# Embedding rows picked by one-hot matmuls: slabs of 512 samples, ids compared from PSUM, one operand buffer

## The diff under test

The picks go by slabs of 512 samples (4 slabs of 4 tiles) in place of units of 256. One comparison now covers two chunks of a table for 512 samples; it reads the ids from a PSUM bank (`idb`, two of them), to which ScalarE copies them as float32, and the row numbers from SBUF. A pick matmul is 512 columns wide and fills the one `pick` bank; there were two. `zturn` is gone: the packed pairs are transposed into the `layer` bank. `eT` has one buffer, and the dot products of tile n stand behind the last bankful of the same tile. All picks of the first slab come ahead of tile 1, and the counts of later ones are set by the table `PICKS`; tiles 12 to 15 have none.

```diff
@@ -3,8 +3,10 @@
 SAMPLES, DIM, FEATURES, DENSE = 2048, 128, 27, 16
 TILE = 128
 TILES = SAMPLES // TILE
-UNIT_TILES = 2
-UNIT = UNIT_TILES * TILE
+SLAB_TILES = 4
+SLAB = SLAB_TILES * TILE
+SLABS = SAMPLES // SLAB
+UNIT = 2 * TILE
 UNITS = SAMPLES // UNIT
 GROUPS, GROUP = 4, 32
 HALF = GROUP // 2
@@ -20,14 +22,18 @@
 ALL = sum(CHUNKS)
 
 
-BUNCHES = 2
-BUNCH = max(CHUNKS) // BUNCHES
-PER_TILE = NP * BUNCHES // UNIT_TILES
-EARLY = NP // 2 * BUNCHES
-BEFORE_DOTS = 4
+
+BUNCH = 2
+SLAB_BUNCHES = ALL // BUNCH
+PICKS = {0: (0, 0, 0, 0, 0, 4), 1: (3, 3, 3, 2, 2, 0), 2: (3, 3, 3, 2, 2, 0), 3: (3, 3, 2, 2, 2, 0)}
+for tile in range(SLAB_TILES, TILES - SLAB_TILES):
+    PICKS[tile] = (3 if tile % 2 else 2, 2, 2, 2, 2, 0)
+for tile in range(TILES - SLAB_TILES, TILES):
+    PICKS[tile] = (0, 0, 0, 0, 0, 0)
 RING = 3
-ID_SLOTS = 4
+ID_SLOTS = 2
 RAW = 4
+TURN_EARLY = 6
 
 SHIFTS = (FEATURES - 1) // 2
 WRAPPED = FEATURES + SHIFTS
...
-        ids_of = sb("ids_of", [128, ID_SLOTS, UNIT], I32)
+        ids_of = sb("ids_of", [128, ID_SLOTS, SLAB], I32)
...
-        onehot = sb("onehot", [128, RING, BUNCH, UNIT], F32R)
-        pickedT = sb("pickedT", [128, 2, NP, UNIT])
-        eT = sb("eT", [128, 2, TILE, FEATURES])
+        onehot = sb("onehot", [128, RING, BUNCH, SLAB], F32R)
+        pickedT = sb("pickedT", [128, 2, NP, SLAB])
+        eT = sb("eT", [128, TILE, FEATURES])
...
-        pick = [pb(f"pick{k}") for k in range(2)]
+        idb = [pb(f"idb{k}") for k in range(2)]
+        pick = pb("pick")
         layer = pb("layer")
-        zturn = pb("zturn")
...
@@ -137,25 +144,27 @@
         layer_filled, layer_copied = sem("layer_filled"), sem("layer_copied")
         y_stored, table_in = [sem(f"y_stored{k}") for k in range(2)], sem("table_in")
 
-        raw_halves = [pickedT[:, 1, :, :].rearrange("p f b -> p (f b)"), eT[:, 1, :, :].rearrange("p b f -> p (b f)")]
+        raw = pickedT[:, 1, :, :].rearrange("p f b -> p (f b)")
 
         def raw_of(k):
 
-            half, at = raw_halves[k % RAW // 2], k % 2 * max(CHUNKS) * DIM
-            return half[:, at:at + CHUNKS[k] * DIM]
+            at = k % RAW * max(CHUNKS) * DIM
+            return raw[:, at:at + CHUNKS[k] * DIM]
...
         def chunks_of(k):
             return slice(FIRST[k] * DIM, (FIRST[k] + CHUNKS[k]) * DIM)
 
+        FEATURE_OF = [k for k in range(NP) for _ in range(CHUNKS[k] // BUNCH)]
+
         def bunch(i):
 
-            u, k, part = i // (NP * BUNCHES), i // BUNCHES % NP, i % BUNCHES
-            n = CHUNKS[k] // BUNCHES
-            return u, k, range(FIRST[k] + part * n, FIRST[k] + (part + 1) * n)
-
-        def trip_of_unit(u):
-
-            return u if u < WHOLE else len(TRIPS) - 1
+            s, c = i // SLAB_BUNCHES, i % SLAB_BUNCHES * BUNCH
+            return s, FEATURE_OF[i % SLAB_BUNCHES], range(c, c + BUNCH)
+
+        def bunches_to(i):
+
+            s, k = i // NP, i % NP
+            return s * SLAB_BUNCHES + FIRST[k] // BUNCH
...
@@ -164,10 +173,16 @@
         def layer_place(trip, m):
 
             t0, t1 = TRIPS[trip]
-            bank = layer if trip < WHOLE else [layer, pick[0], pick[1]][(MLP * (trip - WHOLE) + m) % 3]
+            bank = layer if trip < WHOLE else [layer, pick, idb[0], idb[1]][(MLP * (trip - WHOLE) + m) % 4]
             return bank, (t1 - t0) * TILE
 
-        BUNCHES_IN_ALL = UNITS * NP * BUNCHES
+        def results_before(n):
+
+            if n == TILES - 1:
+                return MLP * (WHOLE + 1)
+            return max(0, MLP * ((n + 1) // 2 - 1) + (0 if n % 2 else H1C))
+
+        BUNCHES_IN_ALL = SLABS * SLAB_BUNCHES
...
@@ -258,36 +274,41 @@
                 nc.scalar.copy(hi[:, chunks_of(k)], raw_of(k)).then_inc(hi_split, 1)
 
             def copy_turned(n, j):
-                if j == 0 and n >= 2:
-                    act.wait_ge(dots_filled, 2 * (n - 1))
-                if j == 0 and n == 1:
-                    act.wait_ge(lo_split, NP)
+                if j == 0 and n >= 1:
+                    act.wait_ge(dots_filled, 2 * n)
                 act.wait_ge(turned_filled, NB * n + j + 1)
                 a, fs = j * PER_BANK, len(BANKFULS[j])
-                nc.scalar.copy(eT[:, n % 2, :, a:a + fs],
+                nc.scalar.copy(eT[:, :, a:a + fs],
                                turned[(NB * n + j) % 2][:, 0:fs * TILE].rearrange("p (f b) -> p b f", f=fs))\
                   .then_inc(turned_copied, 1)
 
+            def copy_ids(i):
+                if i < SLABS * NP:
+                    act.wait_ge(ids_loaded[i % ID_SLOTS], 16 * (i // ID_SLOTS + 1))
+                    if i >= 2:
+                        act.wait_ge(onehot_ready, bunches_to(i - 1))
+                    nc.scalar.copy(idb[i % 2][:, :], ids_of[:, i % ID_SLOTS, :]).then_inc(ids_copied, 1)
+
             picks_seen = [0]
 
             def copy_picks(count):
                 for i in range(picks_seen[0], picks_seen[0] + count):
-                    u, k, _ = bunch(i)
-                    if i % BUNCHES == BUNCHES - 1:
-                        if u >= 2 and k == 0:
-                            act.wait_ge(picked_placed, UNIT_TILES * (u - 1))
+                    s, k, chunks = bunch(i)
+                    if chunks.stop == FIRST[k] + CHUNKS[k]:
+                        copy_ids(s * NP + k + 2)
+                        if s >= 2 and k == 0:
+                            act.wait_ge(picked_placed, SLAB_TILES * (s - 1))
                         act.wait_ge(onehot_used, i + 1)
-                        nc.scalar.copy(pickedT[:, u % 2, k, :], pick[(u * NP + k) % 2][:, 0:UNIT])\
-                          .then_inc(pick_copied, 1)
+                        nc.scalar.copy(pickedT[:, s % 2, k, :], pick[:, :]).then_inc(pick_copied, 1)
                 picks_seen[0] += count
 
             def place_picked(n):
-                u, t = n // UNIT_TILES, n % UNIT_TILES
-                if n >= 2:
-                    act.wait_ge(dots_filled, 2 * (n - 1))
-                act.wait_ge(pick_copied, NP * (u + 1))
-                nc.scalar.copy(eT[:, n % 2, :, NG:FEATURES],
-                               pickedT[:, u % 2, :, t * TILE:(t + 1) * TILE].rearrange("p f b -> p b f"))\
+                s, t = n // SLAB_TILES, n % SLAB_TILES
+                if n >= 1:
+                    act.wait_ge(dots_filled, 2 * n)
+                act.wait_ge(pick_copied, NP * (s + 1))
+                nc.scalar.copy(eT[:, :, NG:FEATURES],
+                               pickedT[:, s % 2, :, t * TILE:(t + 1) * TILE].rearrange("p f b -> p b f"))\
                   .then_inc(picked_placed, 1)
...
@@ -324,68 +345,52 @@
 
             act.wait_ge(dots_cleared, 1)
...
-            split_high(NP // 2)
-            split_high(NP // 2 + 1)
-
-            for n in range(TILES - 1):
+            copy_ids(0)
+            copy_ids(1)
+            split_high(0)
+            split_high(1)
+            for k in range(NP):
+                if k + 2 < NP:
+                    split_high(k + 2)
+                copy_picks(CHUNKS[k] // BUNCH)
+                if k == TURN_EARLY:
+                    for j in range(NB):
+                        copy_turned(0, j)
+            act.wait_ge(weights_loaded, 16 * (PARTS + 4))
+            place_picked(0)
+            copy_picks(PICKS[0][5])
+            for n in range(1, TILES - 1):
                 u = n // 2 - 1
                 copy_turned(n, 0)
-                copy_picks(2)
-                if n % 2 == 1 and u >= 0:
-                    copy_layer(u, 1)
-                elif u >= 1:
-                    copy_layer(u - 1, 5)
+                place_picked(n)
+                copy_picks(PICKS[n][0])
+                if n % 2 and u >= 0:
+                    copy_layer(u, 3)
                 copy_turned(n, 1)
-                if n == 0:
-                    split_high(NP // 2 + 2)
-                copy_picks(2)
-                if n % 2 == 1 and u >= 0:
-                    copy_layer(u, 2)
-                elif u >= 1:
-                    copy_layer(u - 1, 6)
+                pack(n - 1)
+                copy_picks(PICKS[n][1])
+                copy_zT(n - 1)
                 copy_turned(n, 2)
-                if n == 0:
-                    split_high(NP // 2 + 3)
-                copy_picks(2)
-                if n % 2 == 1 and u >= 0:
-                    copy_layer(u, 3)
+                copy_picks(PICKS[n][2])
+                if u >= 0:
+                    copy_layer(u, 4 if n % 2 else 0)
                 copy_turned(n, 3)
...
+                copy_picks(PICKS[n][3])
+                if u >= 0:
+                    copy_layer(u, 5 if n % 2 else 1)
...
@@ -404,19 +409,17 @@
             dve.wait_ge(row_of_loaded, 16)
 
             def one_hots(i):
-                u, k, chunks = bunch(i)
-                n = len(chunks)
-                at = u * NP + k
-                if i % BUNCHES == 0:
-                    dve.wait_ge(ids_loaded[at % ID_SLOTS], 16 * (at // ID_SLOTS + 1))
+                s, k, chunks = bunch(i)
```

(207 more changed lines are left out.)

## The computation

```python
def reference(dense_ctx, ids, tbl_0, ..., tbl_26, W_top1, b_top1, W_top2, b_top2, W_top3):
    # dense_ctx (2048, 16), ids (2048, 27) int32; tables of 1000, 1250, 12500 or 125000 rows x 128, float32
    e = jnp.stack([tbl_0[ids[:, 0]], ..., tbl_26[ids[:, 26]]], axis=1)   # (2048, 27, 128)
    dot = jnp.einsum('bnd,bmd->bnm', e, e)
    z = dot.reshape(2048, 27 * 27)[:, idx]       # idx: the 351 pairs i < j
    h = jnp.concatenate([z, dense_ctx], axis=1)  # (2048, 367)
    h = jnp.maximum(h @ W_top1 + b_top1, 0.0)    # 512
    h = jnp.maximum(h @ W_top2 + b_top2, 0.0)    # 256
    return h @ W_top3                            # (2048, 1)
```

## Where the time went without the edit

| quantity | value |
|---|---|
| device time, median of 3 runs (range) | 442.51 us (441.48 to 445.3) |
| the profiled execution: time, span | 441.79 us, 440.0 us |
| TensorE matmul busy | 364.3 us (83%) |
| VectorE busy; of it the comparisons (x160, mean 1270 ns) | 232.7 us (53%); 196.1 us |
| ScalarE busy | 170.2 us (39%) |
| GpSimd busy | 319.2 us (73%) |
| mean granted TensorE clock | 0.953 |
| TensorE busy from 100 to 400 us; idle there for gathered rows | 266.9 us; 19.0 us |

### Its profile

One profiled execution on the slowest core, in us unless ns is written; L12 is line 12 of the kernel. 1 busy time (PEld: TensorE's weight loads), 2 busy tenths in 40 slices (PEclk: granted clock), 3 DMA queues, 4 the chain that ended last, 5 costly groups with the idle time before them and its releaser, 6 DMA issues.

```text
span 440.0 us, 13589 instructions
## 1 busy us (share of the span) xinstructions
PE 364.3 (83%) x6156; PEld 324.5 (74%) x6156; DVE 232.7 (53%) x203; ACT 170.2 (39%) x283; POOL 319.2 (73%) x276
## 2 busy tenths in 40 slices
PE   1778679779889997979899797997899699987747
PEld 1767669768869897768788697886878489776636
DVE  4779939662739373662738365392838238431010
ACT  2334426251623552251523434262533316343422
POOL 5888878877878777787878787787878778776000
PEclk9998999998998998998989898999999889999997
DMA  6967432242423323232422313332333323222000
GB/s 153 323 209 230 101 81 78 64 98 52 87 74 72 74 60 94 61 91 52 83 69 74 77 49 91 77 78 64 75 83 69 78 57 87 51 50 51 0 3 2
DMA packets 25758, 36.53 MB, mean 83 GB/s; under 512 B 8651, under 2 KB 19668, under 8 KB 25701
## 3 DMA queue, kind: packets, MB, share of 16 engines
q0 software_dynamic: 8704, 17.84, 16.3%
q1 hardware_dynamic: 16708, 17.71, 16.0%
q10 hardware_dynamic: 288, 0.11, 0.1%
HBM read 35.63 MB, written 0.01 MB: 81 GB/s over the span
## 4 chain that ended last, share of the span: by engine, by line
POOL 55%; PE 21%; issue 17%; DMA 3%; ACT 2%; DVE 1%; DVEq 0%; ACTq 0%
POOL rows L182 55%; PE layer L530 5%; PE dots L491 4%; PE pick L475 4%; PE pick L476 3%; DMA rows<-in_tbl,index 3%; PE pick L530 2%; PE turned L455 2%; PE zturn L502 1%; DMA index<-in_ids 0%; ACT h L315 0%; ACT h L317 0%; ACT packed L300 0%; DVE onehot L414 0%; ACT eT L289 0%
## 5 line engine op out<-in xcount | busy, mean ns | idle before, releaser
L182 POOL DMA_INDIRECT rows<-in_tbl,index x272 | 319.0, 1173 | 85.0 <-issue 81.7
L414 DVE TENSOR_TENSOR onehot<-ids_of,row_of 128x1024 fp32r<-128x1024 int32 (+1 forms) x160 | 196.1, 1270 | 108.7 <-PE pick L476 103.1
L475 PE MATMUL pick<-onehot,hi 128*128 128x256 f32 x672 | 185.8, 310 | 26.0 <-DVE lo L423 11.3
L476 PE MATMUL pick<-onehot,lo 128*128 128x256 f32 x672 | 177.3, 297 | 2.4 <-issue 2.4
L475 PEld LDWEIGHTS pick<-onehot,hi 128*128 128x128 f32 x672 | 138.8, 206 | 30.7 <-DVE lo L423 11.6
L476 PEld LDWEIGHTS pick<-onehot,lo 128*128 128x128 f32 x672 | 139.1, 207 | 4.1 <-issue 4.1
L280 ACT COPY pickedT<-pick 128x256 f32<-128x256 f32 x80 | 29.9, 373 | 168.9 <-PE pick L476 168.8
L491 PE MATMUL dots<-eT 128*27 128x27 f32 x4096 | 55.1, 197 | 13.5 <-issue 9.8
L455 PE MATMUL turned<-ident,rows 128*128 128x128 f32 x272 | 45.9, 287 | 22.2 <-DMA rows<-in_tbl,index 22.0
L491 PEld LDWEIGHTS dots<-eT 128*27 128x27 f32 x4096 | 45.7, 108 | 24.5 <-issue 21.5
L431 DVE STREAM_TRANSPOSE pairs<-dots 128x864 f32<-128x864 f32 x16 | 17.3, 1083 | 82.8 <-PE dots L491 82.8
(11 more groups left out here) (26 smaller groups left out, 83.7 us busy)
## 6 DMA issues: line engine op xcount, KB each, us to landing
ids_of<-in_picked_ids SPq DMA_DIRECT2D x80, 128.0 KB
rows<-in_tbl,index POOLq DMA_INDIRECT x272, 3.4
pickedT<-in_picked SPq DMA_DIRECT2D x4, 512.0 KB, 6.4
eT<-in_picked SPq DMA_DIRECT2D x4, 512.0 KB, 6.4
pickedT<-in_picked SPq DMA_DIRECT2D x2, 640.0 KB, 4.0
w1s<-in_w SPq DMA_DIRECT2D x1, 768.0 KB
w2s<-in_w SPq DMA_DIRECT2D x1, 512.0 KB
index<-in_ids SPq DMA_DIRECT2D x1, 202.5 KB, 6.4
```

The source lines that it names most:

```text
L182: pool.indirect_dma_start(rows[:, n % 2, a, :], None, tables[f], bass.IndirectOffsetOnAxis(ap=index[:, n, f:f + 1].bitcast(U32), axis=0),) ...
L414: nc.vector.tensor_tensor(onehot[:, i % RING, 0:n, :], ids_of[:, at % ID_SLOTS, :].unsqueeze(1).to_broadcast([128, n, UNIT]), row_of[:, ch ...
L475: nc.tensor.matmul(bank[:, 0:UNIT], hi[:, part], onehot[:, i % RING, c, :], start=first, stop=False)
L476: op = nc.tensor.matmul(bank[:, 0:UNIT], lo[:, part], onehot[:, i % RING, c, :], start=False, stop=last)
```

## Measured

The edit cost 5.8% of the run time.

The changed kernel took 469.58 us (median of 4 runs, 465.69 to 473.33) against 442.0 us before: ratio 1.0578, 95% interval 1.0484 to 1.0672. By the medians it is 27.6 us slower; 397 us was forecast. Some executions ran in a slower state, at a lower clock: the medians and ranges here hold them, the ratios and intervals leave them out.

A forecast was written before the change was run, and what follows sets the result against it. VectorE was to bound the first slab (76 us), TensorE's work tiles 1 to 11 (261 us, to 337), GpSimd's gathers the end: 337 - 4 + 42 + 2 + 21 = 398 us. Predicted 397 us, range 382 to 416.

The forecast's parts named there:

- The mechanism of the gathers: Gathers beside comparisons: with one operand in PSUM, most of the 63 us that slowed gathers cost GpSimd should go.
- The opening step: Kernel before: GpSimd sets the pace until about 404 us, its 272 gathers having nearly no wait beyond 0.30 us gaps.
- The start: First slab: bound by VectorE, 63 us from about 8 us on; with tile 0's dot products it ends near 76 us.
- The term for stalls in tiles 1 to 11: Tiles 1 to 11: about 1.7 us a tile added for the single pick bank and single operand buffer.
- The busy part: Tiles 1 to 11: 10 us of picks and about 12 us of other TensorE work each.
- The end: After tile 11: GpSimd issues remaining gathers, 42 us from some 4 us before 337 us, then 2 us landing, 21 us tail.
- The tail behind them: Kernel's end: a tail of 21 us, as followed the last transposes in the kernel before.
- The rival named in advance: Whole kernel: comparisons still slow gathers, first slab, single banks and uneven picks add stalls; end near 450 us; slower 0.04.

## Afterwards

### Why the prediction was wrong

The forecast was 397 us (its sum 398) and a faster kernel; measured were 469.58 us against 442.0 us before, a slower one. The main cause of the measured outcome: TensorE set the pace, and the change gave it more to wait for than it took away. With one pick bank it stands still while ScalarE empties it (26.9 us, 2.4 before), and with all 256 dot products of a tile in one run it stands still inside them (25.0 us, 9.8 before). With a second pick bank (at the price of one of the two banks of ids) and four pick matmuls between the halves of the dot products, and the rest of the change left in, the kernel took 441.12 us against 442.42 us before: these two cost the 28 us by which it was slower. The split alone gave 456.91 us, and the second pick bank some 16 us more.

- **The mechanism of the gathers was right.** The forecast said that a comparison with one operand in PSUM would no longer slow GpSimd. A gather went from 1173 to 965 ns in the mean, 319.0 to 262.6 us in all; most of 63 us was forecast to go, 56 went. The Trainium skill, "SBUF — State Buffer", section "Who interferes with whom", says that a VectorE instruction with two SBUF inputs contends with a GpSimd instruction that reads SBUF, and that one with at most one SBUF input does not, outside the modes that use two ports. The traces agree: 1.93 us beside the old comparison, 0.94 and 0.95 us beside the new one.
- **What it was worth was taken from the wrong engine.** The opening step was that GpSimd sets the pace, because it was never idle up to 404 us. But TensorE had waited for its rows only 22.0 us in the whole kernel. The comparison from PSUM alone, put into the kernel before, gave 422.08 us against 443.91 us: 22 us for 58 us of faster gathers, and about half of it came as shorter busy time at a higher clock (in the profiled executions TensorE's idle time fell by 8.6 us, its busy time by 9.7 us, its mean clock went from 0.953 to 0.968). So that the gain equals the 22.0 us of waits is in part luck. The forecast did go over to TensorE for tiles 1 to 11, but the waits it gave it there were too few.
- **The start was right.** Tile 0's dot products were forecast to be done at 76 us; VectorE took them up at 78.7 us.
- **The term for stalls in tiles 1 to 11 was mis-sized.** It was 1.7 us of TensorE's time a tile, of 23.7 us in all, for the single pick bank and the single operand buffer. Measured, TensorE idled 45.7 us between 80 and 368 us, 4.2 us a tile; a tile took (367.9 - 78.7) / 11 = 26.3 us, not 23.7. The busy part was right: 242.3 / 11 = 22.0 us, against 22. Missed were the gaps inside the dot products, up to 2.8 us each, though the page before already showed 9.8 us of them; and that ScalarE casts ids just ahead of the copy that TensorE waits for (a cast of 0.73 us in the tile boundary shown). That is 28 us of the miss.
- **The end was paced by the wrong engine.** Behind tile 11 the forecast counted 61 us: gathers of the last two tiles, landing, and the tail of the last tile. It was 96 us. TensorE takes 18.3 us for a tile without picks (tiles 13 and 14, from 385.3 to 422.0 us), since it still has the three layers to do, waits up to 3.8 us for the packed pairs with no picks to put there, and ran at a mean clock of 0.88. The last gather was issued by 411 us, 43 us behind tile 11 where 38 were counted, but the last transposes began only at 442.5 us: GpSimd was not the limit there. The tail behind them was right, 21.4 us against 21. The end is 35 us of the miss, and with the 28 us and the start's 3 us it makes up the 66 us between 398 and the span of 463.9 us.
- **The rival named in advance was half right.** It had stalls of the slab order and the single banks, and an end near 450 us, but on the condition that comparisons go on slowing the gathers. They did not, and it was slower all the same. With the ids back in SBUF the changed kernel took 462.15 us, no more than with them in PSUM, though the gathers took 71 us more. That run is without ScalarE's 40 casts of ids (24.7 us) too, so it shows that the gathers did not set the pace, and not that their price was nothing.

What is left open: the 19 us between 441.12 us (both repairs) and 422.08 us (the kernel before with ids in PSUM) belong to the slabs, their order, the single bank of ids at the start and the single operand buffer together. The profiled executions put 12.7 us of them into idle time, 10 of it in the last stage (30 us against 20), and 8 us into busy time at a lower clock, but no run parted them. The cost of the single operand buffer alone was not tried.

### What to carry to other kernels

When one engine looks never idle, look at how long the other waited for it before pricing what it would gain: the 22.0 us of waits for rows were near what the faster gathers brought, if in part by luck, and the 63 us of slower instructions were not. A PSUM bank taken for one purpose comes from another, and a single accumulation bank costs a copy and its hand-over each time a group ends in mid-run; one bank of ids and two of picks served better here than two and one (441.12 against 456.91 us, both with the halves apart). A burst of hundreds of tiny matmuls is better cut in parts with long matmuls between them.

### What the runs showed of the hardware

- The idle time inside the dot products has no releaser in the profile: gaps of up to 2.8 us in a run of 256 matmuls of 27 columns and as many weight loads, in 15 of the 16 tiles. The trace ties them to the supply of TensorE's instructions. The instruction queue of the page (q8) moved 0.70 MB in 43 packets of 16 KB, and the trace has the time of each: every one of the 15 gaps ends 1.2 to 1.6 us after the end of such a packet. The gap of 2.43 us in the boundary shown ends at 212.74 us, and a packet ran from 209.93 to 211.39 us. In tile 10 the packet came ahead of the run (335.64 to 336.82 us, the run from 335.92 us on), and the same 256 ran in 3.47 us without a gap. Splitting the run took the gaps of tiles 1 to 11 from 17.3 to 9.3 us; of the 17 that are left in that kernel, 16 end as long after a packet. The Trainium skill, "Runtime: NRT & Kernel Launch", section "Instruction fetch mechanics", says that instructions are refilled in blocks of 16 KiB and that crossing a block is mostly hidden; the packet size agrees, and in such bursts the crossing is not hidden.
- TensorE's clock fell to its lower level (1.2 GHz) where the engine had just stood still, in two places looked at: a granted clock of 1.00 from 210.4 to 212.4 us, within the gap of 2.43 us, and 0.50 from 212.6 to 215.8 us, in the last dot products and the picks behind them (0.42 us apart); then 1.00 again from 216.0 to 220.0 us, with picks 0.23 us apart. The kernel before shows it too: behind a wait of 2.68 us for rows, the clock was 0.50 from 198.8 to 202.0 us. So such a stop can cost more than its own length, and the clock rose where stops were taken away: with the ids in PSUM in the kernel before, the clock of the middle stage rose from 0.96 to 0.99, with both repairs of the changed kernel from 0.95 to 0.98. In the last stage it fell both times, from 0.94 to 0.90 and from 0.88 to 0.84; what lowered it there was not parted.
- A pick matmul of 512 columns came every 0.23 us, two of 256 columns every 0.24 us: the wide form saved about 0.01 us for each pair, by estimate some 7 us over the 672 of the whole kernel.
